# A recurrent block and an eight-expert block on one core: the sort's counts placed behind the gates, the second expert weights prepared later, the scan begun on part of its drive

**Trace summary.** The page is one execution under the profiler, slowest core; times in us unless marked ns, Lnnn a source line. Parts: engine busy times, 40 slices in busy tenths (PEclk is TensorE's granted clock), DMA queues, the critical chain, the costliest instruction groups (busy, mean ns, idle before and its releaser), DMA issues.

```text
span 376.4 us, 11702 instructions
## 1 busy us (share of the span) xinstructions
PE 325.1 (86%) x4052; PEld 249.1 (66%) x4052; DVE 269.8 (72%) x1297; ACT 195.3 (52%) x587; POOL 163.0 (43%) x240
## 2 busy tenths in 40 slices
PE   8599989689788799899899997898999897877970
PEld 7489956676555577677687886676777645665550
DVE  4784697755778677687566664688899765888872
ACT  0238986113333365664566666388876538764210
POOL 6810000177777776777776553444554410000000
PEclk9958999969999589999899998899999989999696
DMA  7999900011511356677566669746574151000102
GB/s 272 199 223 177 174 15 2 0 50 45 203 52 58 112 190 215 215 224 259 180 212 229 232 222 308 253 153 209 196 234 177 60 188 48 30 29 30 48 12 89
DMA packets 44158, 54.81 MB, mean 146 GB/s; under 512 B 6840, under 2 KB 28767, under 8 KB 44095
## 3 DMA queue, kind: packets, MB, share of 16 engines
q1 hardware_dynamic: 37215, 41.46, 37.9%
q0 software_dynamic: 4544, 9.39, 7.8%
q10 hardware_dynamic: 2336, 3.15, 2.7%
HBM read 14.15 MB, written 16.63 MB: 82 GB/s over the span
## 4 chain that ended last, share of the span: by engine, by line
PE 56%; DVE 20%; ACT 8%; issue 7%; ACTq 3%; DMA 3%; POOL 1%; SPq 1%; DVEq 0%; POOLq 0%
PE bank L1130 11%; PE bank L1571 9%; PE bank L1581 6%; PE bank L503 3%; DVE wT L1029 3%; ACTq L594 3%; PE bank L1470 2%; DVE ring L1043 2%; PE bank L1601 2%; PE bank L439 2%; PE bank L1564 2%; PE bank L1549 2%; PE bank L1541 2%; PE bank L1556 2%; DMA token_rows<-rows_out,token_rows_i 2%
## 5 line engine op out<-in xcount | busy, mean ns | idle before, releaser
L1806 POOL DMA_INDIRECT token_rows<-rows_out,token_rows_i x78 | 75.4, 967 | 61.0 <-ACT rows_out L1703 26.6
L1130 PE MATMUL bank<-Mrep,wT 32*32 32x64 f32 x2368 | 66.8, 228 | 16.6 <-DVE wT L1029 16.1
L1130 PEld LDWEIGHTS bank<-Mrep,wT 32*32 32x32 f32 x2368 | 42.4, 108 | 55.1 <-issue 53.1
L1792 POOL DMA_INDIRECT sorted_rows<-late,slots x64 | 62.6, 978 | 19.7 <-issue 14.3
L1696 ACT ACTIVATE desk<-bank,record 128x128 f32<-128x128 f32 x156 | 48.9, 366 | 37.8 <-PE bank L1571 37.5
L1571 PE MATMUL bank<-desk,record 128*128 128x128 f32 x312 | 58.7, 314 | 0.0
L1043 DVE SCALAR_TENSOR_TENSOR ring<-bank,Rho,Dv 128x64 f32<-128x64 f32 x112 | 31.7, 283 | 30.4 <-PE bank L1130 28.5
L1581 PE MATMUL bank<-record,desk 128*128 128x129 f32 x312 | 50.1, 285 | 0.1
L1571 PEld LDWEIGHTS bank<-desk,record 128*128 128x128 f32 x312 | 43.3, 201 | 8.0 <-issue 1.5
L1581 PEld LDWEIGHTS bank<-record,desk 128*128 128x128 f32 x312 | 42.8, 199 | 0.4 <-issue 0.3
L1688 ACT ACTIVATE desk<-bank,cols 128x128 f32<-128x128 f32 x78 | 36.0, 462 | 3.6 <-PE bank L1564 3.6
(11 more groups left out here) (343 smaller groups left out, 640.0 us busy)
## 6 DMA issues: line engine op xcount, KB each, us to landing
record<-experts SPq DMA_DIRECT2D x78, 290.5 KB, 3.0
sorted_rows<-zero_rows SPq DMA_DIRECT2D x2, 2515.5 KB, 28.1
desk<-sorted_rows SPq DMA_DIRECT2D x26, 193.5 KB
pulls<-token_rows SPq DMA_DIRECT2D x8, 516.0 KB, 5.7
X<-in_L_attn_x ACTq DMA_DIRECT2D x4, 512.0 KB, 6.2
out<-xT SPq DMA_DIRECT2D x8, 256.0 KB, 2.0
token_rows<-rows_out,token_rows_i POOLq DMA_INDIRECT x78
experts<-in_L_ffn_ew SPq DMA_DIRECT2D x1, 1024.0 KB, 6.7
```

What stands on the lines that cost most here:

```text
L1130: t = pe.matmul(psY[q], wT[q, 32 * c:32 * c + 32], Mrep[q, c, :], start=(c == 0), stop=(c == 1))
L1792: pool.indirect_dma_start(sorted_rows[h], bass.IndirectOffsetOnAxis(ap=slots[:, j, q:q + 1], axis=0), sort_rows[:, q, :], None)\
L1806: pool.indirect_dma_start(token_rows[h], bass.IndirectOffsetOnAxis(ap=token_rows_i[:, g:g + 1], axis=0), rows_out[:, g % OUT_PLACES, :], N ...
```

**Old kernel.**

- median of 3 executions: 379.48 us
- the profiled execution's own time: 378.27 us
- its span: 376.4 us
- PE busy: 325.1 us (86%)
- DVE busy: 269.8 us (72%)
- ACT busy: 195.3 us (52%)
- POOL busy: 163.0 us (43%)
- POOL, indirect transfers to the sorted rows (L1792): x64, 62.6 us, mean 978 ns
- POOL, indirect transfers back to the tokens' rows (L1806): x78, 75.4 us, mean 967 ns
- mean granted TensorE clock: 0.922

**Reference program.**

```python
def step(state, bc):                       # state: 8 x 64, 512 steps
    b_t, c_t = bc
    s = state @ A_bar + b_t                # A_bar = expm(dt_A * A)
    s = _layernorm(s, ln_st_g, ln_st_b)
    return (s, c_t * s)
...
# attn branch
gate, input_gate = split(x_norm @ gate_w.T + gate_b)       # x_norm: layer norm + conv of 3 rows
Bm = x_norm * sigmoid(input_gate) @ B_w.T + B_b            # the drive of the recurrence
ssm = scan(step, Bm, Cm) @ D_w.T + D_b;  s = ssm * sigmoid(gate)
...
# ffn branch
abel_out = gelu(xn @ abel_w + abel_b)
topw, topi = top_k(xn @ moe_gate_w + moe_gate_b, 2)
h = gelu(einsum('bsd,edh->ebsh', xn, ew1) + eb1);  eo = einsum('ebsh,ehd->ebsd', h, ew2) + eb2
moe_out = einsum('ebsd,bse->bsd', eo, w_dense) @ expm(gens[0]) @ expm(gens[1]) @ expm(gens[2])
gate = sigmoid(concat([abel_out, moe_out]) @ gc_w + gc_b)
ffn = xn + abel_out * (1 - gate) + moe_out * gate
...
out = x + s * silu(ffn)
```

**Patch.**

- The two products that sum the sort's counts stand directly behind the last gate product, no longer behind five squarings of the generators and a drive product; three of the squarings follow them.
- The second expert weights are loaded by the sync engine behind the first ones, not by ScalarE ahead of its small loads; their transposes and copies move out of the Taylor series to between the last squarings, and their rotations into steps 2, 4, 8 and 12 of the scan. The split of the second bias moves from GpSimd to ScalarE and VectorE, steps 2 to 6.
- Before the first step only the first of four drive products is copied (and the second issued); the others, with the last three gating operations, are done in steps 0 to 16, ahead of the positions that read them. The expert table and the top-2 weights are made in steps 9 and 18.
- The first slot of expert work is in step 24 instead of 20; the steps without a slot, the abel, gate, C and mix work are placed anew, and 48 instead of 44 of the 64 scatters are sent by the first slot.
- The four read-backs of the first half are issued five tiles apart instead of together.
- Idle-time products of TensorE (`warm`, `keep_warm`) are taken out of the first steps and put into the first three Taylor terms and around the four round boundaries.

```diff
@@ -280,6 +280,7 @@
             load(router_w, I["L0_ffn_moe_gate_w"], "small_loaded")
             load(abel_in[:, :], I["L0_ffn_abel_w"], "small_loaded")
             load(experts[:, :, 0:F], I["L0_ffn_ew1"].rearrange("e d f -> d e f"), "ew1_loaded")
+            load(ew2, I["L0_ffn_ew2"].rearrange("e (k p) d -> p e k d", p=P), "ew2_loaded")
...
         def B_bank(i):
-            return banks[(5, 0, 5, 4)[i]]
+            return banks[(5, 2, 5, 5)[i]]
 
         DVE_CENTRED = NB // 2
+        EB2_AT = 2
+        ROTATIONS_AT = {2: (0, 1), 4: (2, 3), 8: (4, 5), 12: (6, 7)}
+        LATE_B_AT = {5: 2, 14: 3}
+        GATED_AT = {0: 5, 2: 6, 3: 7}
+        B_COPY_AT = {1: 1, 7: 2, 16: 3}
+        TILES_AT, BIAS_AT, WEIGHTS_AT = 9, 17, 18
+
+        def B_product(pe, i):
+            pe.wait_ge(sem("gated"), min(2 * i + 3, NB))
+            if i == 0:
+                pe.wait_ge(sem("B_centred"), 1)
+            elif i == 1:
+                pe.wait_ge(sem("gens_squared"), 2 * SCALE_STEPS)
+            elif i == 2:
+                pe.wait_ge(sem("B_copied"), 1)
+            else:
+                pe.wait_ge(sem("B_copied"), 3)
+            g = group_order[i]
+            for k in range(7, -1, -1):
+                x = gi[:, 2 * g + k // 4, (k % 4) * P:(k % 4 + 1) * P]
+                wide = min(k, 1)
+                t = pe.matmul(B_bank(i)[:, (k - wide) * S:(k + 1) * S], x, B_wide[:, (1 - wide) * S:2 * S], start=True, stop=True)
+            t.then_inc(sem("B_proj"), 1)
...
-                elif q == 3:
-                    pe.wait_ge(sem("ew2T_copied"), 1)
+                if q < 2:
+                    pe.wait_ge(sem("gate_read"), NB - 1 + q)
+                else:
+                    pe.wait_ge(sem("ew2T_copied"), q - 1)
                 for i in range(4):
-                    t = pe.transpose(banks[3 + q % 3][:, i * P:(i + 1) * P], ew2[:, 2 * q + i // K, i % K, :], ident[:, :])
+                    t = pe.transpose(banks[3 + q % 2][:, i * P:(i + 1) * P], ew2[:, 2 * q + i // K, i % K, :], ident[:, :])
...
                 t.then_inc(sem("taylor_product"), 1)
-                if i == 2:
+                if i < 3:
+                    warm(3)
+                elif i == 3:
...
-                    ew2_transposes(0)
-                elif i >= 4:
+                if i >= 4:
                     z_transposes(i - 4)
-                    if i <= 6:
-                        ew2_transposes(i - 3)
...
             gate_in(3)
             square_gens(0)
             gate_in(4)
+            gate_in(5)
             square_gens(1)
-            gate_in(5)
-            square_gens(2)
             gate_in(6)
-            square_gens(3)
             gate_in(7)
-            square_gens(4)
-            B_product(0)
             pe.wait_ge(sem("counted"), 1)
             pe.wait_ge(sem("logits_read"), 1)
             pe.matmul(banks[6][:, 256:256 + 2 * HALVES * E], earlier[:, :], places[:, :, :, Q - 1:NS:Q], start=True, stop=True)
             pe.matmul(banks[6][:, 288:288 + 2 * HALVES * E], ones[:, :], places[:, :, :, Q - 1:NS:Q], start=True, stop=True).then_inc(sem("count_sums"), 1)
+            square_gens(2)
             pe.wait_ge(sem("scan_matrix"), 2)
             pe.wait_ge(sem("zT_used"), NB)
             for i, m in enumerate((center, AbC)):
@@ -563,24 +547,45 @@
             for c in range(2):
                 t = pe.matmul(banks[7][:, 2 * S + c * S:2 * S + (c + 1) * S], pick[:, c, :], Mx[:, :], start=True, stop=True)
             t.then_inc(sem("scan_bias"), 1)
+            B_product(pe, 0)
+            square_gens(3)
+            ew2_transposes(0)
+            ew2_transposes(1)
+            square_gens(4)
+            ew2_transposes(2)
+            ew2_transposes(3)
             pe.wait_ge(sem("gens_squared"), 2 * SCALE_STEPS)
             pe.matmul(banks[1][:, 0:P], ET[:, 1, :], EX[:, 2, :], start=True, stop=True).then_inc(sem("rot"), 1)
-            B_product(1)
+            pe.wait_ge(sem("B_copied"), 1)
+            for k in range(8, 16, 2):
+                t = pe.matmul(banks[6][:, 320:320 + 2 * S], ones[:, :], Dv[:, k:k + 2, :].rearrange("p k n -> p (k n)"), start=(k == 8), stop=(k == 14))
+            t.then_inc(sem("drive_sum"), 1)
             pe.wait_ge(sem("rot_copied"), 1)
             pe.matmul(banks[1][:, P:2 * P], ET[:, 0, :], R23[:, :], start=True, stop=True).then_inc(sem("rot"), 1)
-            pe.wait_ge(sem("B_copied"), 1)
-            pe.wait_ge(sem("gate_read"), NB)
-            for k in range(8, 16, 2):
-                t = pe.matmul(banks[3][:, 0:2 * S], ones[:, :], Dv[:, k:k + 2, :].rearrange("p k n -> p (k n)"), start=(k == 8), stop=(k == 14))
-            t.then_inc(sem("drive_sum"), 1)
-            ew2_rotation(0)
-            ew2_rotation(1)
-            B_product(2)
-            for e in range(2, E):
-                ew2_rotation(e)
-            pe.wait_ge(sem("scan_biases"), 1)
-            pe.matmul(banks[7][0:E, 256:256 + W], eb2T[:, :], Rall[:, :], start=True, stop=True).then_inc(sem("eb2_rotated"), 1)
-            B_product(3)
+            B_product(pe, 1)
+
+        def late_tensor(pe, t):
+            def ew2_rotation(e):
+                if e == 0:
+                    pe.wait_ge(sem("ew2T_copied"), 4)
+                    pe.wait_ge(sem("rot_copied"), 3)
+                elif e == 1:
+                    pe.wait_ge(sem("B_copied"), 2)
+                else:
+                    pe.wait_ge(sem("ew2r_ready"), e - 1)
+                for k in range(K):
+                    i = pe.matmul(banks[1 + e % 2][:, k * W:(k + 1) * W], ew2T[:, e, k, :], Rall[:, :], start=True, stop=True)
+                i.then_inc(sem("ew2_rotated"), 1)
+
+            if t == EB2_AT:
+                pe.wait_ge(sem("rot_copied"), 3)
+                pe.wait_ge(sem("ew2T_copied"), 4)
+                pe.matmul(banks[3][0:E, 0:W], eb2T[:, :], Rall[:, :], start=True, stop=True).then_inc(sem("eb2_rotated"), 1)
+            if t in ROTATIONS_AT:
+                for e in ROTATIONS_AT[t]:
+                    ew2_rotation(e)
+            if t in LATE_B_AT:
+                B_product(pe, LATE_B_AT[t])
...
-            act.dma_start(ew2, I["L0_ffn_ew2"].rearrange("e (k p) d -> p e k d", p=P)).then_inc(sem("ew2_loaded"), 16)
+            act.wait_ge(sem("zero_ready"), 1)
+            act.activation(cols[:, 24:25], eps_col[:, :], ACT.Sqrt)
...
             gate(3)
             gens_copies(0)
             gate(4)
+            gate(5)
             gens_copies(1)
-            gate(5)
-            gens_copies(2)
             gate(6)
-            gens_copies(3)
             gate(7)
-            gens_copies(4)
             act.wait_ge(sem("margin"), 1)
             act.activation(tw, margin, ACT.Tanh, scale=0.5).then_inc(sem("margin_tanh"), 1)
+            gens_copies(2)
+            gens_copies(3)
+            ew2_copy(0)
+            ew2_copy(1)
+            gens_copies(4)
+            ew2_copy(2)
+            ew2_copy(3)
             act.wait_ge(sem("rot"), 1)
             act.copy(R23[:, :], banks[1][:, 0:P]).then_inc(sem("rot_copied"), 1)
             act.wait_ge(sem("rot"), 2)
             act.copy(Rall[:, 0:P], banks[1][:, P:2 * P]).then_inc(sem("rot_copied"), 1)
-            for e in range(E):
-                rotated_copy(e)
-            act.wait_ge(sem("eb2_rotated"), 1)
-            act.copy(eb2r[:, :], banks[7][0:E, 256:256 + W]).then_inc(sem("eb2_copied"), 1)
+
+        def late_scalar(act, t):
+            def rotated_copy(e):
+                act.wait_ge(sem("ew2_rotated"), e + 1)
+                act.copy(experts[:, e, F:F + K * W], banks[1 + e % 2][:, 0:K * W]).then_inc(sem("ew2r_ready"), 1)
+
+            if t == EB2_AT:
+                act.wait_ge(sem("eb2_rotated"), 1)
+                act.copy(eb2r[:, :], banks[3][0:E, 0:W]).then_inc(sem("eb2_copied"), 1)
+                act.wait_ge(sem("sort_tables"), 1)
+                act.copy(eb2_part[:, 0, 0:W], banks[3][0:E, 0:W]).then_inc(sem("eb2_parts"), 1)
+            elif t in (EB2_AT + 2, EB2_AT + 4):
+                j = (t - EB2_AT) // 2
+                act.wait_ge(sem("eb2_parts"), 2 * j)
+                act.copy(eb2_part[:, j, 0:W], eb2_rest[:, j - 1]).then_inc(sem("eb2_parts"), 1)
+            if t in ROTATIONS_AT:
+                for e in ROTATIONS_AT[t]:
+                    rotated_copy(e)
...
             dve.wait_ge(sem("scan_biases"), 2)
+            dve.tensor_scalar(bias_all[:, 1, :], bias_all[:, 1, :], first_col[:, :], None, ALU.mult).then_inc(sem("scan_biases"), 1)
             B_copy(dve, 0)
-            gated(5)
-            gated(6)
-            gated(7)
-            dve.tensor_scalar(bias_all[:, 1, :], bias_all[:, 1, :], first_col[:, :], None, ALU.mult).then_inc(sem("scan_biases"), 1)
-            B_copy(dve, 1)
-            dve.wait_ge(sem("rot_copied"), 2)
-            dve.tensor_tensor_reduce(R23[:, :], Rall[:, 0:P], gc_w_all[:, P:2 * P], 1.0, 0.0, ALU.mult, ALU.add, rot_gc).then_inc(sem("rot_copied"), 1)
```

(137 more changed lines are left out.)

33 lines of the change are left out of this document (11 added, 22 removed).

**Outcome.** New time over old: 0.9396, so faster.

The changed kernel takes 353.17 us, median of 5 executions (350.44 to 353.58), against 377.01 us before, median of 5 (the three executions above and two more). The ratio is 0.9396, 95% interval 0.9353 to 0.9439: 6% faster, 23.8 us by the medians. The profiled executions lie further apart, 378.27 and 350.44 us, so what is read from the two traces adds up to 27.8 us. The profiled execution of the changed kernel was the fastest of its five, 2.6 us ahead of the next.

What follows compares the result with a forecast made beforehand. The prediction took a serial front ahead of the first step, not any engine's total, as the bound. 379.5 - 9 (first slots) - 4 (read-backs) - 1.5 (fewer scatters) + 1 (boundaries, mix) = 366 us, range 356 to 375.

Steps and rivals of the forecast that it cites:

- serial front: Ahead of the first scan step: this chain, not any engine's total, bounds the kernel; the first step would come 13 us earlier.
- The Taylor series: Series ahead of the gate products: moving the weight transposes out of it gives perhaps 1 to 2 us more.
- The counts: Products summing the sort's counts: some 4 us earlier, at about 64 us, since VectorE's 4.57 us idle time goes.
- From the counts to the first step: Between count products (about 64 us) and first scan step: first drive copy near 68 us, first step near 75 us.
- How much of an earlier first step stays: At the first slots: 9 of 13 us kept, the rest lost to crowded early steps and four more steps before them.
- GpSimd and the sort: Scatters beside expert work: fewer of them there would save another 1 to 2 us, 1.5 us in the sum.
- The read-backs: Mid-scan, from 226.28 us: four issued together hold up the weight records; spacing them five tiles apart saves 4 us.
- Boundaries and mix work: Products at the round boundaries and the last mix work one step later: cost 1 us more.
- The way to the other side: Crowded early steps of 2.3 us instead of 1.8, a falling clock, a waiting tail: about 388 us; slower by over 2%: 0.04.

**Why the direction was right and the size was not.**

The forecast named a serial front as the bound, an earlier first step as the gain, and 366 us, 356 to 375. Measured were 353.2 us. The direction and the mechanism of the front held; the gain was 23.8 us by the medians (27.8 by the two traces) instead of 13.5.

The main cause of the outcome is that the first scan product comes 24.15 us earlier (88.56 to 64.41 us) and little behind it takes that back. By the two traces it is made of three stretches. From the start to the first gate product (the first product of the conv rows with the gate weights, directly behind the Taylor series) it was 47.88 and is 38.32 us, 9.6 us less. From there to the two products that sum the sort's counts it is 13.3 instead of 19.7 us, 6.4 us less. From these to the first scan product it is 12.8 instead of 21.0 us, 8.2 us less.

- **The Taylor series: forecast 1 to 2 us, measured 9.6 us. This is the term that failed.** An estimate from these numbers: with 1.5 us in its place the kernel would have taken about 361 us, inside the range. The term was sized by the weights' transposes alone. ScalarE's instruction stream behind its own loads was not looked at, though the trace of the kernel before holds it. A load of 0.5 KB held ScalarE's queue for 5.58 us behind the load of the second weights, the table load came at 13.97 us, and TensorE stood idle for 3.46 us before the next term at 16.00 us; its clock was then 0.50 from 18 to 31 us. With ScalarE's loads and table load alone put back into the order of before, the first gate product came 4.6 us later, and the whole took 358.2 us instead of 353.2 (3.5 us more by the ratios). Which of the two, the loads or the table load, counted more was not separated. The Trainium skill, Perfetto Trace Analysis, section "What 'DMA-bound' means", reads solid slices on an issuing engine's sequencer track as descriptor generation, not data movement. The trace agrees in that 5.58 us cannot be the moving of 0.5 KB, as the next load took 0.46 us on the same queue; why the issue took so long is not shown. By the Trainium skill, ScalarE: Activation LUTs, section "What ACT_TABLE_LOAD costs", the table load itself takes about 1283 ns; the trace has 1.28 us in both kernels, so its length did not change and only its place could count.
- **The other 5 us of the series** come with the work moved out of it. With the queue order of before and without the added idle products the first gate product stood at 42.66 us, still 5.2 us ahead of before. The four groups of transposes held 2.8 us of the chain of before (1.05, 0.85, 0.44, 0.44 us). The rest goes with the clock, which was back at 1.00 near 20.5 us instead of past 31; which part of the moved work decides that was not isolated, and smaller reorderings (the copies of the small transposes behind one more term) are in it. The added idle products of the series are not the cause: without them the first gate product came at 38.13 us.
- **The queue order pays only with the other part.** On the kernel before, the queue order alone gave 378.6 us, ratio 1.008: the transposes, still in the series, waited 5.97 us for the load that now came later.
- **The counts: forecast 4 us earlier by their place, measured 6.** Put back behind the squarings and the drive product, the count products came 6.3 us later, the first scan product 6.2 us, and the whole took 361.0 us instead of 353.2. The forecast took the idle 4.57 us of VectorE for the gain. But two gating operations that moved behind the counts let VectorE be ready earlier as well, and in that run the idle time was 5.65 us.
- **From the counts to the first step: forecast about 11 us from VectorE's reading of the counts, measured 11.5** (52.95 to 64.41 us; 20.3 before). This step was right. With the rotations, drive products and copies of the early steps put ahead of the first one again, the first scan product came 9.8 us later.
- **How much of an earlier first step stays: forecast 9 of 13 us, by the two traces 22 of 24. This failed too.** The loss was to be four more steps ahead of the first slot and the crowding. The first slot itself comes only 14.3 us earlier (124.47 to 110.13 us), but the number of steps is the same, so the four steps are not lost at the end. The crowding is what is left: the 24 steps up to that point took 45.7 us instead of 43.8, 1.9 us more, at a clock of 1.00 instead of 0.90. At step 76 the changed kernel was still 22.4 us ahead. First steps 4.6, 6.2 and 9.8 us later left the scan 5.5, 7.3 and 10.5 us behind the changed kernel at step 121 in three traces. A fourth trace, of the changed kernel without the idle products of the series and with the same first step (64.20 us), was 2.2 us behind there, so each such figure is uncertain by about 2 us. VectorE and TensorE had room in the early steps: in 64.4 to 109 us they are busy 36.4 and 40.4 of 44.6 us.
- **GpSimd and the sort: forecast 1.5 us, seen 0.1 us** between the scan products of steps 24 and 76 (91.4 and 91.3 us). This is read from the traces alone.
- **The read-backs: forecast 4 us, seen 3.8 us, but by another wait than the forecast named.** From the scan product of step 76 to that of step 84 it took 19.2 us before and 15.5 after. The forecast had the weight records held up. In the trace of before it was VectorE's mix work that waited for the rows themselves, 2.35 us, and TensorE 1.85 us behind it; the step took 3.33 instead of 1.61 us, and the steps to 84 took another 1.9 us more, at a clock of 0.86 from 231 to 243 us. In the changed kernel the same work waits 0.23 us. That the size came out is in part luck. The place of the mix work (step 83 instead of 79) and the spacing of the read-backs changed together, and no run undid either.
- **Boundaries and mix work: forecast 1 us more, not seen.** From the scan product of step 84 to the end it took 133.4 us before and 131.8 after. Runs that differ from the changed kernel in the front alone took 131.9 to 135.3 us there, so 1 us cannot be told apart. The idle products at the round boundaries were not tested alone.
- **The way to the other side** was steps of 2.3 us at a falling clock. The steps were 1.9 us, and the clock rose.

**What to carry to other kernels.**

Before sizing a change in a serial front, follow each engine's instruction stream from its first instruction, with its DMA queue. Here loads issued by a compute engine, a big one ahead of small ones, delayed that engine's first real work, and behind TensorE's idle time its clock was low as well. Moving a load later pays only if what reads it moves too. Where the engines have idle time in the steps behind a serial front, work moved from the front into them can be nearly free: here it cost 1.9 us of some 24. And where a transfer stands in the chain, look for the operation that waited for it before naming the wait.

**What the runs showed of the hardware.**

- The granted clock came back at very different times after idle times of one kind. After 3.46 us idle it was 0.50 until past 31 us in the kernel before, though TensorE was busy for all of the 13 us from 18 to 31. After 3.18 and 3.64 us it was low only until 20.7 and 20.4 us, with TensorE's later work changed. The runs do not tell why.
- With the late work ahead of the scan the clock was 0.50 for 90 to 110 us though TensorE was busy for 17.79 of 20 us; in the 17 us ahead of that it was busy for 11.71.
- From step 121 to the end the same work took 68.1 us in the trace of the changed kernel and 70.3 to 71.5 us in four runs that differ from it in the front alone. The clock there was 0.91 in the first and 0.84 to 0.88 in the four.
